# Recommender tower on 8 cores: pair rows by register-addressed copies, biases opening the PSUM sums, whole-row gathers first, the output stored as four rows

**Profile.** The page is one execution under the profiler, slowest core; times in us unless marked ns, Lnnn a source line. Parts: engine busy times, 40 slices in busy tenths (PEclk is TensorE's granted clock), DMA queues, the critical chain, the costliest instruction groups (busy, mean ns, idle before and its releaser), DMA issues.

```text
span 198.4 us, 2697 instructions; the slowest of 8 cores (188.7 to 198.4 us)
## 1 busy us (share of the span) xinstructions
PE 163.7 (82%) x1025; PEld 147.8 (74%) x1025; DVE 145.8 (73%) x158; ACT 101.2 (51%) x130; POOL 81.0 (41%) x56
## 2 busy tenths in 40 slices
PE   6439999999969796739999999689999999998000
PEld 5229999988848595739998888589999888897000
DVE  4314796949799999999948998999843999970000
ACT  3524759467625543503469876634435987843000
POOL 2894047204099979999820303996000000000000
PEclk9955999999999999988999999999999999999855
DMA  5889999999993263333378999998775589800000
GB/s 81 255 243 312 296 331 329 335 308 274 303 354 142 83 215 107 106 109 106 125 256 173 351 260 314 340 329 282 285 228 161 187 273 304 267 3 0 0 0 0
DMA packets 13035, 41.81 MB, mean 211 GB/s; under 512 B 2759, under 2 KB 2887, under 8 KB 13022
## 3 DMA queue, kind: packets, MB, share of 16 engines
q1 hardware_dynamic: 10686, 37.43, 58.0%
q0 software_dynamic: 2336, 4.20, 9.4%
HBM read 45.81 MB, written 0.00 MB: 231 GB/s over the span
## 4 chain that ended last, share of the span: by engine, by line
PE 54%; DVE 21%; DMA 9%; issue 5%; ACT 2%; POOL 0%; DVEq 0%; POOLq 0%; ACTq 0%
PE acc_ps L462 10%; PE acc_ps L464 10%; PE acc_ps L463 10%; DVE wsp L736 10%; DVE rows L798 8%; PE acc_ps L538 7%; PE acc_ps L540 7%; PE acc_ps L539 7%; DMA wraw<-units 5%; PE fill_ps L430 3%; DMA rows<-tables,lists 3%; DVE X L753 2%; DMA num_sb<-numbers 1%; ACT wsp L556 1%; DVE rows L777 1%
## 5 line engine op out<-in xcount | busy, mean ns | idle before, releaser
L736 DVE TENSOR_TENSOR wsp<-wraw,wsp 128x1024 fp32r<-128x1024 f32 x69 | 93.7, 1388 | 16.0 <-ACT wsp L556 15.6
L556 ACT ACTIVATE wsp<-wraw 128x1024 fp32r<-128x1024 f32 x69 | 71.9, 1059 | 32.9 <-PE acc_ps L464 18.9
L462 PE MATMUL acc_ps<-X,wsp 128*128 128x256 f32 x192 | 56.9, 296 | 4.8 <-DVE X L753 4.8
L463 PE MATMUL acc_ps<-X,wsp 128*128 128x256 f32 x192 | 55.6, 290 | 0.0
L464 PE MATMUL acc_ps<-X,wsp 128*128 128x256 f32 x192 | 55.6, 289 | 0.0
L538 PE MATMUL acc_ps<-wsp,X 128*128 128x512 f32 (+1 forms) x114 | 43.6, 382 | 0.0
L540 PE MATMUL acc_ps<-wsp,X 128*128 128x512 f32 (+1 forms) x114 | 42.6, 374 | 0.0
L539 PE MATMUL acc_ps<-wsp,X 128*128 128x512 f32 (+1 forms) x114 | 42.5, 373 | 0.0
L462 PEld LDWEIGHTS acc_ps<-X,wsp 128*128 128x128 f32 x192 | 38.2, 199 | 5.6 <-issue 5.6
L463 PEld LDWEIGHTS acc_ps<-X,wsp 128*128 128x128 f32 x192 | 38.2, 199 | 0.1
L464 PEld LDWEIGHTS acc_ps<-X,wsp 128*128 128x128 f32 x192 | 38.1, 198 | 0.0
(11 more groups left out here) (78 smaller groups left out, 95.0 us busy)
## 6 DMA issues: line engine op xcount, KB each, us to landing
wraw<-units SPq DMA_DIRECT2D x69, 512.0 KB, 7.5
late<-late_bias SPq DMA_DIRECT2D x1, 640.0 KB, 15.1
pair<-dense SPq DMA_DIRECT2D x1, 324.0 KB
rows<-tables,lists POOLq DMA_INDIRECT x10, 9.5
staged<-bias_rows SPq DMA_DIRECT2D x1, 141.1 KB
rem<-tables,lists POOLq DMA_INDIRECT x8, 5.7
ident<-ident_in SPq DMA_DIRECT2D x1, 72.0 KB, 5.2
num_sb<-numbers SPq DMA_DIRECT2D x1, 44.0 KB, 2.5
```

The lines of the kernel that those rows point to most:

```text
L462: pe.matmul(out, w[:, 0, :], x[:, :, 0, :], start=first, stop=False)
L463: pe.matmul(out, w[:, 0, :], x[:, :, 1, :], start=False, stop=False)
L556: act.activation(wsp[:, u % SPLIT, 0, :], wraw[:, u % RAW, :], ACT.Copy).then_inc(w_hi, 1)
L736: dve.tensor_tensor(wsp[:, u % SPLIT, 1, :], wraw[:, u % RAW, :], wsp[:, u % SPLIT, 0, :].bitcast(f32), ALU.subtract).then_inc(w_split, 1)
```

**Old kernel.**

| what | value |
|---|---|
| time, median of 3 runs | 201.44 us (199.49 to 203.75) |
| profiled execution: its own time / its span on the slowest core (core 2) | 200.66 us / 198.4 us |
| spans of cores 0 to 7 | 193.0, 189.9, 198.4, 191.4, 198.3, 190.1, 193.3, 188.7 us |
| busy, core 2: PE / PEld / DVE / ACT / POOL | 163.7 / 147.8 / 145.8 / 101.2 / 81.0 us |
| blends into the pair rows on VectorE (L798) | 14 of 128x512, 22.7 us |
| last VectorE instruction ends | 184.0 us |
| wait for the store of y, cores 0 / 5 / 7 | 7.0 / 6.8 / 6.3 us |
| last VectorE result on cores 0 / 5 / 7 | 185.2 / 182.5 / 181.5 us |
| loads of the numbers (44 KB), issue to landing | 2.5 us |

**Computes.**

```python
e = stack([tbl_f[ids[:, f]] for f in range(8)], axis=1)        # 1024 x 8 x 1024
t = tanh(relu(e[:, not_idx] @ Wn1 + bn1) @ Wn2 + bn2)          # two fields
iv = e.at[:, not_idx, :].set(t)
def pair_fuse(pairs, W1, b1, W2, b2):
    v = concatenate([iv[:, pairs[:, 0]], iv[:, pairs[:, 1]]], axis=-1)
    return relu(v @ W1 + b1) @ W2 + b2
and_out = pair_fuse([[0, 1], [2, 3]], Wa1, ba1, Wa2, ba2)
or_out = pair_fuse([[4, 5]], Wo1, bo1, Wo2, bo2)
z = (and_out.sum(1) + or_out.sum(1) + einsum('bfh,f->bh', iv, remaining)) / count
h = relu(concatenate([z, dense_ctx], 1) @ W_top1 + b_top1)
y = relu(h @ W_top2 + b_top2) @ W_top3                          # 1024 x 1
```

**Patch.** The not rows are gathered whole and first, and the weight units from the second on wait for those two gathers; the biases are loaded and split later, and matmuls with them open the PSUM sums of n2 and z. So n2 is read out of PSUM by ScalarE's tanh alone. Pair slots are gathered without being cleared; after each half of n2, VectorE copies every pair row from the row `come_from[slot]` (a not result, or itself), a register that it loads from SBUF. GpSimd does gathers only; VectorE adds the unpaired not results. The warm-up matmuls on zeros grow from 10 and 2 to 18, then 3 or 2 after each early fill. y goes through a 32x32 block transpose and is stored as four rows of 32 values.

```diff
-L_NOT, L_PAIR, L_REST, LISTS = 0, 2 * NOTS, 2 * NOTS + SLOTS - NOTS, 2 * NOTS + SLOTS - NOTS + F
+L_NOT, L_PAIR, L_REST, L_FROM = 0, NOTS, SLOTS, SLOTS + F
-WARM_UPS, WARM_MORE = 10, 2
+WARM_UPS, WARM_BETWEEN, WARM_MORE = 18, 3, 2
-    [Fill(-1, -1, "row", s, k, blocks=1) for k in range(2) for s in range(NOTS)]
-    + [Fill(0, s, "row", s, 2, blocks=2) for s in range(NOTS)]
-    + [Fill(u, p, "row", s, FB) for s, (u, p) in enumerate(((0, 3), (1, 0)))]
-    + [Fill(AT["n2", 1] + u, p, "field", s, 0) for u, p, s in ((1, 1, 2), (2, 0, 4), (2, 1, 5), (3, 0, 3))]
+    [Fill(-1, -1, "row", 0, 0), Fill(-1, -1, "row", 0, FB), Fill(-1, -1, "row", 1, 0, blocks=2)]
+    + [Fill(0, 0, "row", 1, 2, blocks=2), Fill(0, 2, "row", 1, FB)]
+    + [Fill(AT["n2", 1] + u, p, "field", s, 0) for s, (u, p) in zip(FIRST + SECOND, ((0, 1), (1, 0), (1, 1), (2, 0)))]
...
@@ SyncE @@
             sp.dma_start(num_sb[:, :], numbers).then_inc(lists_in, 16)
-            sp.dma_start(bias_raw, bias_rows).then_inc(bias_in, 16)
             load(0)
             sp.dma_start(ident[:, :], ident_in).then_inc(ident_in_sem, 16)
+            sp.wait_ge(sent, NOTS)
             load(1)
-            sp.wait_ge(sent, 1)
-            load(2)
-            sp.wait_ge(sent, 2)
-            for u in range(3, RAW):
+            sp.dma_start(bias_raw, bias_rows).then_inc(bias_in, 16)
+            for u in range(2, RAW):
                 load(u)
...
-            sp.wait_ge(y_ready, 1)
-            sp.dma_start(y_dram, y_sb[:, :]).then_inc(y_out, 16)
+            sp.wait_ge(y_turned, 1)
+            sp.dma_start(y_dram.rearrange("(q x) o -> q (x o)", x=Y_TILE), y_rows[0:P:Y_TILE, :]).then_inc(y_out, 16)
...
@@ GpSimd @@
+            for s in range(NOTS):
+                gather(rows[:, s, :], tables, L_NOT + s, row_in[s])
+                pool.memset(mark[:, s:s + 1], 0.0).then_inc(sent, 1)
+            pool.wait_ge(lists_ready, 2)
             for s in range(NOTS, SLOTS):
-                clear(rows[:, s, :])
+                gather(rows[:, s, :], tables, L_PAIR + s - NOTS, row_in[s])
...
-                    pool.tensor_tensor(part, negated[:, k, cols], is_not[:, k, f.slot:f.slot + 1].to_broadcast([P, COLS]),
-                                       ALU.mult).then_inc(pool_scaled, 1)
-                    pool.tensor_tensor(rows[:, f.slot, cols], rows[:, f.slot, cols], part, ALU.add).then_inc(pool_blended, 1)
...
@@ TensorE @@
+            def add_bias(ps, row):
+                pe.wait_ge(bias_split, 1)
+                pe.matmul(ps, bias_sp[:, COLS + row * P:COLS + (row + 1) * P], bias_sp[:, 0:COLS], start=True, stop=False)
...
-            pe.wait_ge(bias_split, 1)
-            for row in range(BIASES):
-                broadcast(row)
             pe.wait_ge(ident_in_sem, 16)
             for n, f in fills_at(-1):
                 fill(n, f)
-            warm_up(acc_ps[0], WARM_MORE)
+                warm_up(acc_ps[0], WARM_BETWEEN if f.slot == 0 else WARM_MORE)
...
+                if name in BIAS_ROW:
+                    for r in range(SUMS[i]):
+                        add_bias(bank(i, r)[:, :], BIAS_ROW[name] + c)
+                    begun = [True] * SUMS[i]
...
@@ ScalarE @@
+            def turn_nots(u, i, r):
+                c = STAGES[i][1]
+                act.wait_ge(unit_done, u + 1)
+                act.activation(nots[:, r, c * COLS:(c + 1) * COLS], bank(i, r)[:, :], ACT.Tanh).then_inc(act_read, 1)
...
@@ VectorE @@
-                    dve.scalar_tensor_tensor(half, negated[:, k, cols],
-                                             is_not[:, k, f.slot:f.slot + 1], half, ALU.mult, ALU.add).then_inc(done, 1)
...
+            def place(c):
+                half = slice(c * COLS, (c + 1) * COLS)
+                for n in FIELD_FILLS:
+                    slot = FILLS[n].slot
+                    if FILLS[n].k0 == c * FB:
+                        dve.wait_ge(row_in[slot], 16)
+                        wait_read(dve, STAGE_NO["n2", c], NOTS - 1)
+                        dve.tensor_copy(rows[:, slot:slot + 1, half],
+                                        rows[:, bass.ds(come_from[slot], 1), half]).then_inc(placed, 1)
+            def add_nots_left():
+                dve.wait_ge(rem_in, 16 * F)
+                dve.wait_ge(counted, 1)
+                for k in range(NOTS):
+                    if k:
+                        dve.wait_ge(rem_steps, k)
+                    dve.scalar_tensor_tensor(rem[:, :], nots[:, k, :], left_not[:, k:k + 1], rem[:, :],
+                                             ALU.mult, ALU.add).then_inc(rem_steps, 1)
...
+                dve.transpose(y_rows[:, :], y_sb[:, :]).then_inc(y_turned, 1)
...
+                if u == SOURCES_AT:
+                    come_from = {s: dve.value_load(lists[0:1, L_FROM + s:L_FROM + s + 1], min_val=0, max_val=SLOTS - 1)
+                                 for s in range(NOTS, SLOTS)}
+                if u in PLACE_AT:
+                    place(PLACE_AT[u])
+                if u == NOTS_LEFT_AT:
+                    add_nots_left()
```

More of the change, by code:

```diff
@@ L22 @@
 SLOTS = NOTS + 2 * ANDS + 2 * ORS
-L_NOT, L_PAIR, L_REST, LISTS = 0, 2 * NOTS, 2 * NOTS + SLOTS - NOTS, 2 * NOTS + SLOTS - NOTS + F
+L_NOT, L_PAIR, L_REST, L_FROM = 0, NOTS, SLOTS, SLOTS + F
+LISTS = L_FROM + SLOTS
 SKIP = 1 << 20
@@ L35 @@
 X_AND, X_OR, X_HID, X_Z, X_T1 = 0, 1, (6, 7), 6, 7
-X_BIAS, X_WARM = 2, 3
+X_WARM = 3
 FIRST, SECOND = (2, 4), (3, 5)
@@ L74 @@
 BIASES = 4
+BIAS_AT = 1
 LATE_BIAS = {"o1": 0}
@@ L85 @@
 DSTACK = 2 * 32 + DIN
+Y_TILE = 32
 D_ONES, D_W, D_BIAS, DCOLS = P, 2 * P, 2 * P + T1, 2 * P + T1 + T2
-NUMBERS = F + F + SLOTS + SLOTS * F
+NUMBERS = F + F + SLOTS + SLOTS * F + SLOTS
 Fill = namedtuple("Fill", "unit part kind slot k0 stage result blocks", defaults=(0, 0, FB))
@@ L102 @@
 FILLS = (
-    [Fill(-1, -1, "row", s, k, blocks=1) for k in range(2) for s in range(NOTS)]
-    + [Fill(0, s, "row", s, 2, blocks=2) for s in range(NOTS)]
-    + [Fill(u, p, "row", s, FB) for s, (u, p) in enumerate(((0, 3), (1, 0)))]
-    + [Fill(AT["n2", 1] + u, p, "field", s, 0) for u, p, s in ((1, 1, 2), (2, 0, 4), (2, 1, 5), (3, 0, 3))]
-    + [Fill(AT["a1", 0] + u, p, "field", s, FB) for s, (u, p) in zip(FIRST + SECOND, ((2, 1), (2, 3), (4, 1), (4, 3)))]
-    + [Fill(AT["a1", 0] + u, 1, "field", s, k) for u, s, k in ((6, 6, 0), (7, 6, FB), (8, 7, 0), (10, 7, FB))]
+    [Fill(-1, -1, "row", 0, 0), Fill(-1, -1, "row", 0, FB), Fill(-1, -1, "row", 1, 0, blocks=2)]
+    + [Fill(0, 0, "row", 1, 2, blocks=2), Fill(0, 2, "row", 1, FB)]
+    + [Fill(AT["n2", 1] + u, p, "field", s, 0) for s, (u, p) in zip(FIRST + SECOND, ((0, 1), (1, 0), (1, 1), (2, 0)))]
+    + [Fill(AT["a1", 0] + u, p, "field", s, FB) for s, (u, p) in zip(FIRST + SECOND, ((1, 3), (2, 1), (3, 1), (3, 3)))]
+    + [Fill(AT["a1", 0] + u, 1, "field", s, k) for u, s, k in ((4, 6, 0), (5, 7, 0), (6, 6, FB), (7, 7, FB))]
     + [from_stage("relu", AT["o1", 1] + 2, 0, X_OR, 0, "o1"),
@@ L116 @@
 FIELD_FILLS = [n for n, f in enumerate(FILLS) if f.kind == "field"]
-POOL_FIELDS = [n for n in FIELD_FILLS if FILLS[n].slot in X_HID or (FILLS[n].slot, FILLS[n].k0) == (SECOND[1], 0)]
-DVE_FIELDS = [n for n in FIELD_FILLS if n not in POOL_FIELDS]
+PLACED = [n for c in range(2) for n in FIELD_FILLS if FILLS[n].k0 == c * FB]
 STAGED = 4
-BLEND_AT = [AT["n2", 1] - 1] * 2 + [AT["n2", 1]] + [AT["a1", 0] - 1] * 2 + [AT["a1", 0] + 1, AT["a1", 0] + 2]
+PLACE_AT = {AT["n2", c + 1] - 1 if c == 0 else AT["a1", 0] - 1: c for c in range(2)}
+NOTS_LEFT_AT = AT["a1", 1] + 1
 PAIRS_AT = {AT["a1", 1] + 1: 0, AT["z", 0] - 1: 1}
@@ L128 @@
 UNPAIRED_AT = AT["n1", 1]
+SOURCES_AT = AT["n1", 1] + 3
 UNPAIRED_FROM = AT["n2", 0] + 4
@@ L158, in read_by_act @@
 def read_by_act(stage):
-    return STAGES[stage][0] in TURNED + ("t1",)
+    return STAGES[stage][0] in TURNED + ("n2", "t1")
 def read_count(stage, result):
@@ L194, in tower @@
         pair = sb("pair", [P, ANDS, COLS])
-        bias = sb("bias", [P, BIASES, COLS])
+        bias_sp = sb("bias_sp", [BSTACK, COLS + PICK], f32r)
         late = sb("late", [P, LATE_COLS])
@@ L209, in tower @@
         tmp = sb("tmp", [P, SLOTS])
+        stays = sb("stays", [P, SLOTS])
         left = sb("left", [P, F])
@@ L212, in tower @@
         share = sb("share", [P, 1])
-        mark = sb("mark", [P, 2])
-        y_sb = sb("y_sb", [P, 1])
+        mark = sb("mark", [P, NOTS])
+        y_sb = sb("y_sb", [P, Y_TILE])
+        y_rows = sb("y_rows", [P, Y_TILE])
         bias_raw = staged[0:BSTACK, :, :].rearrange("p a b -> p (a b)")[:, 0:COLS + BIASES]
-        bias_sp = X[0:BSTACK, X_BIAS, :, :, :].rearrange("p a b c -> p (a b c)")
-        scaled = staged[:, 2:, :].rearrange("p a b -> p (a b)")
         zeros = X[:, X_WARM, :, :, :].rearrange("p a b c -> p (a b c)")
-        product = rows[:, FIRST[0], :]
         dense_raw = pair[0:DSTACK, :, :].rearrange("p a b -> p (a b)")
         last_x = pair[:, 0, 0:T1 // 2].rearrange("p (k x) -> p k x", x=P)
-        negated = rows[:, 0:NOTS, :]
```

(120 more changed lines are left out.)

**Effect.** The edit saved 11.1% of the run time.

| what | before | after |
|---|---|---|
| the ten runs of each: median (lowest to highest) | 202.58 us (199.43 to 217.79) | 195.74 us (178.06 to 196.98) |
| ratio after / before, 95% interval | | 0.8889 [0.8786, 0.8993] |
| the same kernel once more, beside the kernel before on one chip | 202.0 us | 178.07 us (177.65 to 178.22), ratio 0.8816 [0.8785, 0.8848] |
| spans of cores 0 to 7 in that second series | | 175.5, 174.6, 174.7, 174.2, 171.8, 176.3, 175.4, 171.4 us |

A forecast was written before the change was run, and what follows sets the result against it. The prediction took the kernel to be bound by TensorE where it is fed, with gains in three other places: 201.4 - 10 (end) - 8.3 (middle) - 2 (start) = 181.1 us. It forecast 181 us, range 175.5 to 188 us.

The forecast's parts named there:

- the end: After the last VectorE result: y stored as four rows instead of 128 small pieces; slowest core gains about 10 us.
- the middle: From 52 to 88 us, and to 130 us: copies replace blends, VectorE falls to about 20.5 us, TensorE bounds; gain about 8.3 us.
- the start: First products, from 14.7 to 19 us at half clock: longer warm-ups keep the clock up, 4.4 us become 2.5, gain about 2 us.
- the 2.5 us that I took from a load: Final store of y: as four rows it should land like the small load of numbers at the start, about 2.5 us.
- I took core 0: End of computing: core 0 ends 0.8 us after the profiled core, so the slowest core gains about 10 us, not 11.
- not 0.6: Pair rows before 88 us: twelve copies estimated at 0.6 us each, 7.2 us, from a 1024-wide operation's 1.2 us.
- the 2 us that I left for the way from tanh to product: Middle: of 11.7 us TensorE idle, 2 stay for the way from tanh over copies and transposes into the products.
- the sentence that GpSimd's arithmetic goes too, off the path: Middle: the change also removes GpSimd's arithmetic, taken to lie off the path; no gain given for it.
- The whole-row gathers, for which I counted nothing: Start: whole-row gathers move twice the bytes but meet fewer weight loads; nothing counted for that.

**Why the prediction was right in its sum, and which steps missed.**

**The main cause.** The kernel went from about 202 to 178.1 us, ratio 0.8816 [0.8785, 0.8848] in a series of its own. Two things made it. With the four-row store alone in the kernel before, it took 193.05 us: 7.4 us less than the 200.44 us of the kernel before beside it, or 9 to 14 us by the interval of the ratio (0.9425 [0.9296, 0.9555]), which doesn't agree with these medians. The other 15.0 us are mostly GpSimd's arithmetic, which had slowed VectorE's own: with the ten multiplications and ten additions added to GpSimd again, useless and awaited by nobody, the kernel after took 190.07 us, 12.0 more. That VectorE has half as many operations for the pair rows counts for about 3.5 us: with 24 masked additions in place of the 12 copies it took 181.62 us. The parts are from separate runs and need not add exactly, and GpSimd's last five operations, of 1024 columns, were put back in no run.

**The forecast of 181 us with 175.5 to 188 held, faster with 0.95.** Its sum was 10 for the end, 8.3 for the middle, 2 for the start.

**The end, 10 us: the wait fell as forecast, the term was probably too large.** The wait for y fell from 6.2 to 7.3 us on seven cores and 13.6 us on core 2 to 1.0 us on all, better than the 2.5 us that I took from a load. The step from there to 10 us was wrong: I took core 0, whose last result came 0.8 us after core 2's, for the next slowest. It is core 4. Its span was 198.3 us, as long as core 2's, with a wait of only 7.2 us. That wait, and core 4's last result:

```profile
SPq L181 <- DMA y<-y_sb: 7.2, 1, 7.2
...
189.91 0.42 DVE L827 SCALAR_TENSOR_TENSOR staged<-acc_ps,late 128x256 f32<-128x256 f32 x1 [2.53 <-PE acc_ps L532]
```

Core 4 ended its computing 6 us after core 2, so a store of 1.0 us and a transpose of 0.2 us bring the slowest core of that execution from 198.4 to an estimated 192.3 us, 6 us and not 10. In the trace of the run with the store alone the slowest core took 192.0 us. The medians of that run give 7.4 us; only its ratio, 9 to 14 us, is on the side of the 10. For a tiny transfer the Trainium skill (DMA: Bandwidth & Descriptors, Latency and other measured facts) gives a minimum HBM round trip of about 800 ns, whatever the size. The 1.0 us of the four rows of 128 bytes agrees with it; the same 512 bytes as 128 pieces of 4 bytes, at 6.2 to 13.6 us, lay far above that minimum. Why one core waited twice as long as the rest was not tested.

**The middle, 8.3 us: the mechanism was half right, the term was too small.** That VectorE bounded the stretch before and TensorE would after is what the traces show: TensorE's idle time from 52 to 88 us fell from 9.3 to 0.6 us. The copies cost 0.43 us each, not 0.6, and of the 2 us that I left for the way from tanh to product 0.6 to 0.8 were used. The step that failed is the sentence that GpSimd's arithmetic goes too, off the path. It was not off the path: it lengthened VectorE's operations. The blends took 1658 ns beside it and 746 without it, the weight subtractions 1522 and 1224, and those that read PSUM 676 and 687. I had read 1.6 us as the blend's own price, although the same timeline shows a 1024-wide subtraction at 1.23 us at 50.8 us, before GpSimd's arithmetic begins (54.7 us). The stretch that I looked at was also too short. On core 4 of the kernel before, GpSimd's last five operations did the same at 116 to 132 us. VectorE there:

```profile
114.88 5.18 DVE L736 TENSOR_TENSOR wsp<-wraw,wsp 128x1024 fp32r<-128x1024 f32 x3
119.99 0.68 DVE L748 SCALAR_TENSOR_TENSOR X<-fill_ps,X 128x512 fp32r<-128x512 f32 x1
120.59 12.26 DVE L736 TENSOR_TENSOR wsp<-wraw,wsp 128x1024 fp32r<-128x1024 f32 x4
132.77 0.68 DVE L777 TENSOR_TENSOR staged<-acc_ps,late 128x512 f32<-128x512 f32 x1
```

The last four of GpSimd's five, same core and time:

```profile
119.06 3.27 POOL L398 TENSOR_TENSOR rem<-rem,rows 128x1024 f32<-128x1024 f32 x1
122.41 2.76 POOL L394 TENSOR_TENSOR rows<-rows,left_not 128x1024 f32<-128x1024 f32 x1
125.24 3.25 POOL L398 TENSOR_TENSOR rem<-rem,rows 128x1024 f32<-128x1024 f32 x1
128.57 3.20 POOL L403 TENSOR_TENSOR rem<-rem,bias 128x1024 f32<-128x1024 f32 x1
```

Four subtractions took 12.26 us, 3.1 each, about as long as one GpSimd operation (2.8 to 3.3); the two at 0.68 us read PSUM. TensorE waited 5.6 us for the or pair's first-layer result (o1), which VectorE could only read at 132.77 us, behind them, and its products then stepped at half clock. All eight cores had such a wait, 1.7 to 5.6 us, and after the change it is gone: two 1024-wide additions on VectorE, 1.3 us each, do that work. The Trainium skill (SBUF — State Buffer, Who interferes with whom) says that a VectorE instruction with two SBUF inputs contends with a GpSimd instruction that reads SBUF, that copies in a 2-port mode do too, and that the loser blocks for the whole instruction; one with at most one SBUF input, outside these modes, does not. This case's traces agree: beside GpSimd's arithmetic the subtraction and the blend (two SBUF inputs each) and the copy (432 ns alone, 1439 beside it) were slowed, the readers of PSUM were not.

**The start, 2 us: missed.** Longer warm-ups were to save 2 us of half clock. With the warm-ups short again the kernel took 178.31 us against 178.07, no difference. The whole-row gathers, for which I counted nothing, let the first product start later (14.4 to 18.3 us after, 12.4 to 15.0 before), and after a pause of up to 4.95 us before it the first products stepped at half clock on five of eight cores with the long warm-ups, on all eight with the short ones. Nor was the row the last limit: gathered in halves again, the first product started at 11.6 to 12.5 us, but the second weight unit came into ScalarE's hands only at 17.6 us, and the kernel took 178.28 us. Half gathers with an earlier load of that unit were not tried, so whether the start holds any time stays open.

So the misses lay on opposite sides, and that the sum came within 3 us of the measured time is in part luck. The start was 2 us too many, and the end by the medians 2.6 too many. The middle was too few: from the kernel with the new store alone to the kernel after it was 15.0 us, where 8.3 for the middle and 2 for the start were forecast. The traces say the same: the stretch from the first tanh to the second a1 result took 99.5 us on core 2 and 107.9 on core 4 of the kernel before, and 87.3 on every core of the kernel after, 12 and 21 us less. The gain of the middle was largest on the core that the end had left out.

**What to carry to other kernels.**

When an operation takes more than twice what its size and its siblings suggest, look at what GpSimd does in the same microseconds before taking the number as its price: moving work from VectorE to GpSimd can cost more VectorE time than it saves (here fourteen blends took 22.7 us beside ten done on GpSimd, and all twenty-four took 16.1 us on VectorE alone), and an engine that nobody waits for can still set the pace. Removing such work pays in every stretch where it ran, also outside the one that the diff names. And a fast first product is worth nothing if the next weight unit is not there: follow the start through its second and third wait before booking a gain for the first. Before booking a gain at the end, look at every core for the one that will be slowest once the wait is gone.

**What the runs showed of the hardware that was not expected.**

- Storing 512 bytes as 128 pieces of 4 bytes took 6.2 to 7.3 us to be done on seven cores and 13.6 us on one; as four rows of 128 bytes 1.0 us on all eight, behind a 128x32 transpose of 0.21 us.
- A 128x512 fp32 copy between SBUF tiles whose source comes from a register took 0.35 to 0.43 us. The same copy beside GpSimd's arithmetic took 1.44 us on average.
- Twenty GpSimd operations of 128x512 (1.4 and 1.7 us on average) added 12.0 us to a kernel in which VectorE was busy 25.5 of 36 us and nobody waited for GpSimd.
- TensorE's pauses cost twice: after the 5.6 us wait on core 4 of the kernel before, its products stepped by 0.21 us instead of 0.12, and the granted clock over 130 to 160 us was 0.89.
